# Second attention: score banks for even and odd units, a rotary ring of two banks instead of three

**Profile.** One profiled execution on the slowest core, in us unless ns is written; L12 is line 12 of the kernel. 1 busy time (PEld: TensorE's weight loads), 2 busy tenths in 40 slices (PEclk: granted clock), 3 DMA queues, 4 the chain that ended last, 5 costly groups with the idle time before them and its releaser, 6 DMA issues.

```text
span 434.9 us, 8877 instructions
## 1 busy us (share of the span) xinstructions
PE 388.2 (89%) x3504; PEld 321.4 (74%) x3504; DVE 332.1 (76%) x722; ACT 203.4 (47%) x352; POOL 201.7 (46%) x208
## 2 busy tenths in 40 slices
PE   8888788889898999897879599998899899999996
PEld 3566565679766888764657388997788788878975
DVE  6679898989864675679999979995677977845445
ACT  3546566657542443341422555335725545544521
POOL 2234545343415877641754586964126533940220
PEclk9999999999998999999999989999999999999999
DMA  8612020101406333000000000004000000000001
GB/s 288 250 26 69 26 69 26 45 2 44 180 21 210 126 96 98 25 20 2 0 1 2 0 2 2 3 0 170 0 2 2 1 2 0 2 2 0 2 2 48
DMA packets 6663, 20.24 MB, mean 47 GB/s; under 512 B 984, under 2 KB 1240, under 8 KB 6368
## 3 DMA queue, kind: packets, MB, share of 16 engines
q1 hardware_dynamic: 6624, 19.70, 13.3%
HBM read 19.13 MB, written 0.56 MB: 45 GB/s over the span
## 4 chain that ended last, share of the span: by engine, by line
PE 45%; DVE 33%; POOL 8%; issue 8%; ACT 5%; DVEq 0%; POOLq 0%; ACTq 0%
PE ps L1434 9%; PE ps L197 6%; PE ps L198 5%; PE ps L1131 4%; PE ps L191 4%; PE ps L192 4%; PE ps L193 4%; DVE qB L1648 2%; DVE den L1572 2%; PE ps L889 2%; DVE prob L1566 2%; POOL stg L340 2%; DVE q_min L1579 1%; DVE mx L1564 1%; POOL rs L328 1%
## 5 line engine op out<-in xcount | busy, mean ns | idle before, releaser
L1434 PEld LDWEIGHTS ps<-q1s,hid 128*128 128x128 f32 (+1 forms) x512 | 63.8, 190 | 9.1 <-issue 4.5
L1434 PE MATMUL ps<-q1s,hid 128*128 128x128 f32 (+1 forms) x512 | 66.4, 277 | 1.3 <-DVE hid L2064 1.3
L2077 DVE SCALAR_TENSOR_TENSOR hid<-ps,msc,act 128x512 f32<-128x512 f32 x56 | 41.8, 748 | 30.6 <-PE ps L1434 24.5
L866 ACT ACTIVATE act<-ps,msc 128x512 f32<-128x512 f32 x56 | 38.2, 686 | 53.6 <-PE ps L198 51.8
L197 PE MATMUL ps<-xh,w13T 128*128 128x512 f32 x112 | 49.2, 439 | 3.7 <-ACT act L866 1.2
L198 PE MATMUL ps<-xl,w13T 128*128 128x512 f32 x112 | 44.1, 394 | 0.0
L513 POOL TENSOR_TENSOR room<-room,hid 128x512 f32<-128x512 f32 x14 | 17.9, 1278 | 54.3 <-DVE hid L2064 54.2
L399 POOL TENSOR_TENSOR hid<-hid,room 128x512 f32<-128x512 f32 x22 | 29.7, 1355 | 22.4 <-DVE hid L1742 11.3
L334 POOL TENSOR_TENSOR prob<-prob,rden 128x512 f32<-128x512 f32 x24 | 24.7, 1041 | 24.9 <-DVE rden L1574 24.9
L551 ACT ACTIVATE prob<-prob 128x512 f32<-128x512 f32 x26 | 16.3, 626 | 33.2 <-DVE prob L1959 17.0
L1742 DVE TENSOR_TENSOR hid<-act,ps 128x512 f32<-128x512 f32 x22 | 15.1, 685 | 21.9 <-ACT act L706 17.1
(11 more groups left out here) (264 smaller groups left out, 1044.2 us busy)
## 6 DMA issues: line engine op xcount, KB each, us to landing
room<-gates_dram SPq DMA_DIRECT2D x10, 512.0 KB, 5.6
stg<-wm_dram SPq DMA_DIRECT2D x8, 448.0 KB, 3.8
wst<-w_dram SPq DMA_DIRECT2D x8, 257.0 KB, 3.9
st<-wm_dram SPq DMA_DIRECT2D x4, 448.0 KB, 5.1
st<-wl_dram SPq DMA_DIRECT2D x1, 1280.0 KB, 10.1
room<-gu_dram SPq DMA_DIRECT2D x1, 1152.0 KB, 5.3
cT<-ctx_dram SPq DMA_DIRECT2D x2, 512.0 KB, 6.5
room<-d_dram SPq DMA_DIRECT2D x1, 704.0 KB, 6.5
```

The lines of the kernel that those rows point to most:

```text
L866: nc.scalar.activation(act[:, c, :], bank(c), ACT.Silu, scale=msc[:, g:g + 1]).then_inc(s["m_act"], 1)
L1434: ins = T.matmul(ps[:, 6 + c, P * t:P * t + P], hid[r, c, P * t:P * t + P], w2T[r, m, :], start=(m == lo and t == 0), stop=(m == hi), skip ...
L2077: V.scalar_tensor_tensor(hid[:, c, :], bank(2 + c), msc[:, g:g + 1], act[:, c, :], ALU.mult, ALU.mult).then_inc(s["m_up"], 1)
```

**Starting point.**

| what | value |
|---|---|
| median of three runs | 436.82 us |
| profiled execution, its time | 436.68 us |
| its span | 434.9 us |
| busy PE / DVE / ACT / POOL over the span | 388.2 / 332.1 / 203.4 / 201.7 us |
| 230 to 240 us: PE, DVE busy | 9.14, 9.93 us |
| 240 to 250 us: PE, DVE busy | 5.90, 9.56 us |
| 250 to 260 us: PE, DVE busy; granted clock | 8.99, 7.66 us; 0.83 |
| 260 to 270 us: PE, DVE busy; granted clock | 10.00, 9.97 us; 1.00 |
| 270 to 280 us: PE, DVE busy | 10.00, 9.42 us |
| 280 to 290 us: PE, DVE busy | 10.00, 9.69 us |

**Reference program.**

```python
q = (xn @ qgroup(w_q).T).reshape(B, S, H, HD).transpose(0, 2, 1, 3)
k = qgroup(k)
...
q = q * cos + rot_half(q) * sin
k = k * cos + rot_half(k) * sin
...
v = qgroup(v)
scores = jnp.einsum('bhqd,bhkd->bhqk', q, k) / np.float32(np.sqrt(HD))
...
attn = jax.nn.softmax(scores, axis=-1)
o = jnp.einsum('bhqk,bhkd->bhqd', attn, v).transpose(0, 2, 1, 3).reshape(B, S, H * HD)
h = hidden_states + o @ qgroup(w_o).T
```

**Change tried.** Even units keep bank 4 for their scores and odd units get bank 2, so the scores of unit n wait for the subtraction of unit n - 2. The ring of the rotary projections is banks 0 and 1 instead of 0, 1 and 2, so projection m waits for the product of m - 2. TensorE's order in the stage is written anew; VectorE's, ScalarE's and GpSimd's orders stay, as do the number and the size of all operations.

```diff
@@ -1218,9 +1218,9 @@
                 x0, x1 = xh[:, 512 * c:512 * c + 512], xl[:, 512 * c:512 * c + 512]
                 for k in parts:
                     m = 4 * n + 2 * i + k
-                    if m >= 3:
-                        pe.wait_ge(s["r_q1" if m % 2 else "r_q2"], (m - 3) // 2 + 1)
-                    mm2(bank(m % 3), (wqR if k else wqT)[:, 2 * hp + i, :], x0, x1).then_inc(s["r_ps"], 1)
+                    if m >= 2:
+                        pe.wait_ge(s["r_q2" if m % 2 else "r_q1"], (m - 2) // 2 + 1)
+                    mm2(bank(m % 2), (wqR if k else wqT)[:, 2 * hp + i, :], x0, x1).then_inc(s["r_ps"], 1)
 
             def turn_keys(c, h):
 
@@ -1244,13 +1244,14 @@
                 pe.wait_ge(s["k_act"], 2 * c + hp // 2 + 1)
                 if n == 0:
                     pe.wait_ge(s["kv_raw"], 6)
-                else:
-                    pe.wait_ge(s["a_sub"], U0 + n)
-                T.matmul(bank(4), idb[:], caub[:].unsqueeze(1).to_broadcast([P, 8, S]), start=True, stop=False,
+                elif n > 1:
+                    pe.wait_ge(s["a_sub"], U0 + n - 1)
+                scores_b = 2 if n % 2 else 4
+                T.matmul(bank(scores_b), idb[:], caub[:].unsqueeze(1).to_broadcast([P, 8, S]), start=True, stop=False,
                          skip_group_check=True)
                 for b in range(8):
                     o = 512 * c + S * b
-                    ins = T.matmul(ps[:, 4, S * b:S * b + S], qbd[:, 8 * (n % 2) + b, :, :], kT[:, hp // 2, o:o + S],
+                    ins = T.matmul(ps[:, scores_b, S * b:S * b + S], qbd[:, 8 * (n % 2) + b, :, :], kT[:, hp // 2, o:o + S],
                                    start=False, stop=True, skip_group_check=True)
                 ins.then_inc(s["a_scores"], 1)
 
@@ -1313,49 +1314,44 @@
             unit_scores(0)
             rotate(1, 1)
             rotate(2, 0)
-            rotate(2, 1, (0,))
             unit_scores(1)
-            rotate(2, 1, (1,))
+            rotate(2, 1)
+            turn_keys(0, 1)
             rotate(3, 0)
-            turn_keys(0, 1)
+            unit_scores(2)
             rotate(3, 1)
-            unit_scores(2)
             unit_turn(0)
             rotate(4, 0, (0,))
+            unit_scores(3)
+            rotate(4, 0, (1,))
             pe.wait_ge(s["q_round"], 20 + 8)
             keep_busy(6, 8)
-            unit_scores(3)
-            rotate(4, 0, (1,))
-            rotate(4, 1, (0,))
             unit_turn(1)
             keep_busy(6, 6)
-            rotate(4, 1, (1,))
-            rotate(5, 0, (0,))
+            rotate(4, 1)
             turn_keys(1, 0)
             unit_values(0)
-            rotate(5, 0, (1,))
-            rotate(5, 1)
             unit_scores(4)
+            rotate(5, 0)
+            rotate(5, 1, (0,))
             unit_turn(2)
             unit_values(1)
+            rotate(5, 1, (1,))
+            unit_scores(5)
             rotate(6, 0)
-            unit_scores(5)
             unit_values(2)
-            rotate(6, 1, (0,))
             unit_turn(3)
-            rotate(6, 1, (1,))
-            rotate(7, 0, (0,))
+            rotate(6, 1)
             turn_keys(1, 1)
-            rotate(7, 0, (1,))
+            rotate(7, 0)
             unit_turn(4)
-            rotate(7, 1, (0,))
+            unit_scores(6)
             unit_values(3)
-            unit_scores(6)
-            rotate(7, 1, (1,))
+            rotate(7, 1)
+            unit_scores(7)
             unit_output(0)
             unit_values(4)
             unit_turn(5)
-            unit_scores(7)
             unit_values(5)
             unit_output(1)
             unit_turn(6)
@@ -1941,22 +1937,22 @@
                     if b >= 2:
                         dve.wait_ge(s["r_q"], b - 1)
                     V.scalar_tensor_tensor(dst[:, b % 2, :].rearrange("p (b q) -> p b q", q=S),
-                                           bank((2 * b + k) % 3).rearrange("p (b q) -> p b q", q=S),
+                                           bank((2 * b + k) % 2).rearrange("p (b q) -> p b q", q=S),
                                            scale[:, h:h + 1], table, ALU.mult, ALU.mult).then_inc(s[done], 1)
 
-            scores_b = bank(4).rearrange("p (b k) -> p b k", k=S)
+            scores_b = [bank(b).rearrange("p (b k) -> p b k", k=S) for b in (4, 2)]
 
             def unit_top(n):
 
                 dve.wait_ge(s["a_scores"], U0 + n + 1)
-                V.tensor_reduce(mx[:, 8 * (n % 2):8 * (n % 2) + 8], scores_b, AX, ALU.max).then_inc(s["a_max"], 1)
+                V.tensor_reduce(mx[:, 8 * (n % 2):8 * (n % 2) + 8], scores_b[n % 2], AX, ALU.max).then_inc(s["a_max"], 1)
 
             def unit_minus(n):
 
                 dve.wait_ge(s["a_max"], U0 + n + 1)
                 if n >= 2:
                     dve.wait_ge(s["a_attT"], U0 + n - 1)
-                V.tensor_tensor(prob[:, n % 2, :].rearrange("p (b k) -> p b k", k=S), scores_b,
+                V.tensor_tensor(prob[:, n % 2, :].rearrange("p (b k) -> p b k", k=S), scores_b[n % 2],
                                 per_group(mx[:, 8 * (n % 2):8 * (n % 2) + 8], 8, S), ALU.subtract).then_inc(s["a_sub"], 1)
 
             def unit_sum(n):
```

**Forecast.** It took VectorE to bound the stage to about 250 us, then TensorE and VectorE almost equally. VectorE's 2 to 3 us plus 1 to 2 us at the last scores, less 0.6, gave about 3.7 us: 440.5 us, range 436.9 to 443.2.

**Outcome.** The edit cost 4.0% of the run time.

The changed kernel takes 456.19 us at the median against 436.78 us for the kernel before beside it; the ratio is 1.040, with an interval of 1.0367 to 1.0433, so it is slower by about 17.5 us (0.040 of 436.8). The profiled execution took 452.43 us with a span of 450.6 us, 15.7 us over the span of before.

The account below looks back on a forecast made before the run.

Parts of the forecast that it names:

- 2 to 3 us kept by VectorE: Largest term of the sum: the lag VectorE keeps after the late rotations of unit 5, being full from there on.
- the removed wait: Scores waiting on the subtraction of the unit before: small, 0.60 us ahead of the scores at 257.30, subtracted in the sum.
- VectorE would get the rotations of unit 5 late: Second half of rotation (5,0) lands near 258.0 to 258.3 instead of 255.81; VectorE 2.2 to 2.5 us later, keeping about 3.
- about 0.6 us more: Extra VectorE delay because half of rotation (5,1) stands behind a turn and the values of unit 1.
- the scores of unit 5 would find about 2 us of idle time ahead: Scores of unit 5, at 262.06 before, start near 263 with 2 us of idle TensorE ahead, following GpSimd's later sum.
- TensorE would stand 1 to 2 us for the last sum: Scores of unit 7, asked for right after the last rotation, stop TensorE 1 to 2 us; 3.4 us of work waits behind.
- The way to the other side: TensorE runs ahead, VectorE's 2.12 us wait shrinks, kernel ends at 435.0 us; chance of faster by over 0.5%: 0.13.

**Why the direction was right and the size wrong.**

The prediction was 440.5 us, in a range of 436.9 to 443.2, from a lag of 3.7 us. The kernel became slower by 4.0%, about 17.5 us. The main cause is the new order of TensorE's work, not the banks: with the new banks and the old order the kernel took 440.31 us (ratio 1.0052, against 1.040), and with only two places of the order put back, the rotations of unit 5 ahead of the scores of unit 4 and the scores of unit 7 behind the turn of unit 5, it took 441.81 us (1.0092). The prediction named both places and the right direction, and put too small a cost on each. (Its own terms, 2 to 3 us kept by VectorE and 1 to 2 us at the last scores less 0.6 us, give 2.4 to 4.4 us; its 3.7 us is inside, not the middle.)

**That the removed wait is worth little: right.** The scores no longer wait for the subtraction of the unit before; that wait was 0.60 us in the kernel before at unit 4. Where the scores of unit 7 alone were asked for early, unit 7's maximum was taken at 284.12 us, as without the move.

**That VectorE would get the rotations of unit 5 late: right, but under half the size.** The prediction put VectorE's second product of rotation (5,0), the first pair of projections of unit 5, 2.2 to 2.5 us later, and let VectorE keep about 3 us. It was 3.80 us later, 1.25 us of which came with the second key turning, which the prediction had left at its old time. The second product of rotation (5,1) was 6.86 us later. The step that failed first is the term for it: half of (5,1) stands behind a turn and the values of unit 1, "about 0.6 us more". It was 3.06 us more. The term counted TensorE's work and left out what that work waits for. The values of unit 1 stood still for 1.80 us until ScalarE had copied unit 0's result out of the same banks. ScalarE had those copies in line behind the exponential of unit 3, which waited for VectorE's subtraction, which waited for the late rotation. So a delay of VectorE came back to VectorE through ScalarE and TensorE. The Trainium skill says in Perfetto Trace Analysis, section Tensor Engine Instruction (MATMUL, LD_WEIGHTS), that ScalarE, VectorE and GpSimd are strict queues; the trace agrees: the copies start at 261.52 us, right behind the exponential at 260.98 us, although the values that they copy had been ready since about 256 us. With these rotations ahead again the kernel took 448.35 us, 7.2 us less by its ratio. Nor did VectorE keep only what it had: it waited another 1.96 us for rotation (7,1), whose projections now stand behind the scores of unit 6, and its lag there was 9.73 us.

**That the scores of unit 5 would find about 2 us of idle time ahead: right in size, by luck in part.** It was 2.25 us, but they started at 266.80 us and not near 263, since products and sum both came later than forecast.

**That TensorE would stand 1 to 2 us for the last sum: near, 2.44 us; what follows from it was missed.** The prediction took this wait as the whole cost of asking for the scores of unit 7 at once; this is the second term that was too small. In the measured run the lag was 9.73 us at VectorE's first product of rotation (7,1) and 16.87 us at the turn of unit 5, which now stands behind the early scores. VectorE needs this turn: the subtraction of unit 7 writes to the buffer that it reads. VectorE stood for 4.44 us; before, it had no wait there. With the last scores alone moved early in the otherwise old order, the kernel took 447.11 us against 440.31 us, 7.0 us more by the ratios, with a wait of 4.55 us; with them alone put back in the changed kernel it took 450.23 us, 4.7 us less by the ratios.

**The clock: missed.** The sum had all matmuls at the length of the rows of before. After the wait of 2.44 us the granted clock fell to 0.50, that is 1.2 of 2.4 GHz, and the scores and the output behind it took 3.51 and 3.59 us, where the same work at full clock took 1.90 and 2.00 us: 3.2 us more. Where the last scores alone were moved early, the matmuls behind the wait took 3.3 us more than at full clock, and VectorE's subtraction for unit 7 came 4.51 us later. The clock also fell at about 241 and 269 us, behind waits of 1.33 and 2.25 us. With idle matmuls in four of the waits the clock stayed at 1.00 from 260 to 300 us and the kernel took 451.67 us, 3.7 us less by its ratio. So filling these four waits gave back about a fifth of the loss, between a twentieth and two fifths by the intervals, and in these traces the clock fell only in or behind waits. The Trainium skill says in TensorE: Matmul & The Clock Gate, section What's actually happening, that the clock is set by how busy the engine has been of late. By that rule a wait can cost more than its own length, and the trace agrees at the last scores: a wait of 2.44 us, and 3.2 us more for the matmuls behind it.

**The way to the other side did not come.** It had TensorE run ahead, VectorE's wait of 2.12 us at rotation (5,0) shrink and the kernel end at 435.0 us; the wait at that rotation grew to 4.63 us.

What stays open is the 0.9% that is left with the two places put back, less the 0.5% of the banks. The rest of the new order still stands there: VectorE waits 0.55 us for a rotation of unit 3 that used to be ready, and 1.97 us for rotation (7,1), where its only wait before was 0.48 us. The intervals of the two ratios, 1.0057 to 1.0127 and 1.0033 to 1.0072, overlap, so this remainder is not resolved.

**What to carry to other kernels.**

Buffers that let an operation start early are a gain only if what it reads is ready too. Put ahead of other work on an in-order engine, an operation that has to wait holds up everything behind it; ask for each piece behind it who needs it next, through buffers being set free as much as through data. When a lag is summed up, follow it once around the loop of all engines, including the copies that free a bank, and price TensorE's work behind each new wait at the half clock as well as at the full one: in this kernel that was 3.2 us behind a wait of 2.44 us.

**What the runs showed of the hardware.**

The granted clock fell behind waits of TensorE that were shorter than I had thought to matter. In the changed kernel it went to 0.50 at 241.3 us, with a wait of 1.33 us that had ended at 239.35 us, and again at about 268.6 and 285.7 us, with waits of 2.25 and 2.44 us ended at 266.80 and 285.54 us. The length of a wait alone did not decide it: behind a wait of 1.80 us that ended at 262.73 us the clock stayed at 1.00, while in the kernel with the scores of unit 7 put back a wait of 1.81 us at the same place was followed by 0.50 from 264 us on. The clock varies between executions of one kernel: the changed kernel had spans of 450.6 and 454.6 us at mean clocks of 0.972 and 0.961. The mean clock alone does not give the time: the kernel with the banks alone took 440.7 us at 0.971 and 440.6 us at 0.984. The kernel with filled waits stayed between 450.6 and 452.7 us, against 452.4, 456.0, 456.4 and 460.6 us for the four of the changed one.
